# Top-2 expert feed-forward: dense over all eight experts, or over token-expert pairs sorted by expert

**Trace summary.** The page is one execution under the profiler, slowest core; times in us unless marked ns, Lnnn a source line. Parts: engine busy times, 40 slices in busy tenths (PEclk is TensorE's granted clock), DMA queues, the critical chain, the costliest instruction groups (busy, mean ns, idle before and its releaser), DMA issues. The chain is left out here.

```text
span 1882.0 us, 30927 instructions
## 1 busy us (share of the span) xinstructions
PE 1568.7 (83%) x10286; PEld 1266.2 (67%) x10286; DVE 1258.2 (67%) x2859; ACT 936.8 (50%) x2074; POOL 471.3 (25%) x465
## 2 busy tenths in 40 slices
PE   3899846999998588888988889999998599588886
PEld 3666425887877477766776758898886388455554
DVE  4677364656564687678776759777675755579786
ACT  1566523444442676668676755344343434255452
POOL 2111003656564422122121200000001331214433
PEclk9799777999999799999999989999999799699998
DMA  3322062555554400000000010000004200222110
GB/s 124 117 87 85 21 223 71 141 131 128 145 125 78 132 7 7 6 0 6 6 6 0 1 68 1 1 1 0 0 1 138 69 1 0 82 75 75 63 59 23
DMA packets 81168, 108.34 MB, mean 58 GB/s; under 512 B 13104, under 2 KB 75312, under 8 KB 78512
## 3 DMA queue, kind: packets, MB, share of 16 engines
q1 hardware_dynamic: 64256, 85.33, 13.6%
q0 software_dynamic: 12288, 16.79, 5.1%
q10 hardware_dynamic: 4528, 4.98, 0.8%
HBM read 66.68 MB, written 14.68 MB: 43 GB/s over the span
## 5 line engine op out<-in xcount | busy, mean ns | idle before, releaser
L926 DVE TENSOR_REDUCE a_nmax<-a_s 128x2 f32<-128x512 f32 x256 | 171.0, 685 | 94.3 <-PE a_s L841 94.0
L1112 ACT ACTIVATE a_probT<-a_t 128x512 f32<-128x512 f32 x256 | 151.8, 601 | 162.5 <-PE a_t L845 136.1
L578 POOL TENSOR_TENSOR a_k_hi<-a_k_hi,a_k_lo 64x256 fp32r<-64x256 f32 x128 | 93.3, 729 | 324.6 <-ACT a_k_hi L502 315.1
L841 PE MATMUL a_s<-a_ka,a_qa 48*128 48x256 f32 x512 | 123.8, 343 | 42.0 <-DVE a_nmax L926 21.5
L841 PEld LDWEIGHTS a_s<-a_ka,a_qa 48*128 48x128 f32 x512 | 78.9, 202 | 102.1 <-issue 55.4
L515 ACT ACTIVATE a_prob<-a_score,a_nmax 128x256 f32<-128x256 f32 x256 | 119.3, 473 | 50.1 <-DVE a_nmax L422 48.8
L422 DVE TENSOR_REDUCE a_nmax<-a_score 128x2 f32<-128x512 f32 x128 | 88.3, 690 | 74.7 <-PE a_score L298 72.8
L845 PE MATMUL a_t<-a_qa,a_ka 50*128 50x256 f32 x512 | 123.5, 340 | 2.2 <-DMA a_qa<-a_m_lo 1.2
L1583 POOL DMA_INDIRECT x_rows<-f_hn,f_scatter_row x64 | 109.6, 1713 | 29.9 <-issue 19.0
L524 ACT COPY a_probT<-a_T 128x512 f32<-128x512 f32 x128 | 75.2, 589 | 82.3 <-PE a_T L306 80.8
L1540 ACT ACTIVATE f_gate<-f_gate 128x512 f32<-128x512 f32 x64 | 38.3, 598 | 149.5 <-PE f_gate L1372 127.9
(11 more groups left out here) (335 smaller groups left out, 5009.2 us busy)
## 6 DMA issues: line engine op xcount, KB each, us to landing
area_odd<-in_L_experts SPq DMA_DIRECT2D x15, 1536.0 KB, 7.6
a_ctxT<-in_ctxT SPq DMA_DIRECT2D x64, 128.0 KB, 2.6
a_ka<-a_k_hi SPq DMA_DIRECT2D x128, 64.0 KB, 2.6
a_qa<-a_q_hi SPq DMA_DIRECT2D x128, 64.0 KB, 2.6
area_odd<-in_L_W SPq DMA_DIRECT2D x2, 3072.0 KB, 11.2
a_ka<-a_k_lo SPq DMA_DIRECT2D x64, 64.0 KB, 2.6
a_qa<-a_q_lo SPq DMA_DIRECT2D x64, 64.0 KB, 2.6
x_rows<-x_tok SPq DMA_DIRECT2D x1, 2048.0 KB, 7.6
```

The source lines that it names most:

```text
L578: nc.gpsimd.tensor_tensor(k_hi[other, h, :], k_hi[own, h, :].bitcast(F32), k_lo[own, h ^ 1, :].bitcast(F32), ALU.add).then_inc(sem["k_copy ...
L841: last_s = nc.tensor.matmul(ps_s[i][:, half, :], qa[rows, u % RING, j, half * P:(half + 1) * P], ka[rows, u % RING, j, :], start=True, sto ...
L926: nc.vector.tensor_reduce(nmax[:, u % 2, :, i * PPU + j], ps_s[i][:, :, :], AX.X, ALU.max, negate=True).then_inc(sem["nmax"], 1)
L1112: nc.scalar.activation(probT[:, t % NPT, i, :, :], ps_t[i][:, :, :], ACT.Exp).then_inc(sem["exp"], 1)
```

**Old kernel.**

| | before |
|---|---|
| median of 3 runs | 1884.03 us (1883.06 to 1896.45) |
| profiled execution, own time | 1883.76 us |
| its span in the profile | 1882.0 us |
| TensorE matmul busy | 1568.7 us (83%) |
| VectorE busy | 1258.2 us (67%) |
| ScalarE busy | 936.8 us (50%) |
| GpSimd busy | 471.3 us (25%) |
| mean granted TensorE clock | 0.928 |

**Computes.**

```python
logits = xf @ router_w.T                       # xf: layer-normalised tokens, 2048 x 256
probs = jax.nn.sigmoid(logits)
topw, sel = jax.lax.top_k(probs, 2)
topw = topw / (topw.sum(-1, keepdims=True) + 1e-20)
combine = jnp.sum(topw[:, :, None] * (sel[:, :, None] == jnp.arange(8)), axis=1)
h = jnp.square(jax.nn.relu(jnp.einsum('td,edw->tew', xf, W1e)))
y = jnp.einsum('tew,ewd->ted', h, W2e)
out = jnp.einsum('ted,te->td', y, combine)     # x = x + out
```

**Modification.** The stage no longer computes all experts for all tokens. It normalises all 16 tiles of 128 tokens, routes them, chooses two experts per token, and gives each of the 4096 token-expert pairs a slot in a list sorted by expert, each expert padded to whole tiles: 39 tiles at most. It writes the normalised rows to DRAM twice, inverts the slot table by matmul, and then for each tile gathers 128 rows by index from DRAM (GpSimd), transposes them, multiplies by the weights at an offset held in a register, always 512 wide, squares, transposes back, multiplies by the second matrix, and scatters the rows to DRAM. The next stage reads both rows of every token back and adds them to x with their shares. Core of the diff:

```diff
 def context_attention:
+            def take(f):
+                dve.wait_ge(sem[f"y{f}"], 32)
+                for i in range(2):
+                    for t in range(f * TB, (f + 1) * TB):
+                        xt = chip.x[:, t, :]
+                        last = nc.vector.scalar_tensor_tensor(xt, chip.pair_out[:, i, t, :], chip.share[:, i, t:t + 1], xt, ALU.mult, ALU.add)
+                    last.then_inc(sem["taken"], 1)
+                    dve.wait_ge(sem["taken"], 2 * f + i + 1)
...
             for f in range(2):
+                take(f)
                 stats(f)
                 norm(f)
             largest(0)
-            with dve.Fori(0, B - 2) as b:
+            for b in range(B - 2):
+                take(b + 2)
                 stats(b + 2)
...
+            for f in range(B):
+                for i in range(2):
+                    half = chip.y_rows[i * B * S:(i + 1) * B * S, :].rearrange("(t p) d -> p t d", p=P)
+                    act.dma_start(chip.pair_out[:, i, f * TB:(f + 1) * TB, :], half[:, f * TB:(f + 1) * TB, :]).then_inc(sem[f"y{f}"], 16)
             keep_hT(0)
 def top2_experts:
+    NP = 2 * TILES
+    NT = NP + E - 1
+    NROW, NZ, NQ = 6, 4, 2
+            # TensorE
+            def up(t, at):
+                pe.wait_ge(sem["rowsT_lo"], t + 1)
+                after(pe, sem["relu"], t - 1)
+                for kc in range(KC):
+                    for i, (h, W) in enumerate(three(rowsT_hi, rowsT_lo, W1_hi, W1_lo)):
+                        last = nc.tensor.matmul(ps_u[t % 2][:, :], h[:, t % NQ, kc, :], W[:, kc, bass.ds(at * (2 * P), FF)],
+                                                start=(kc == 0 and i == 0), stop=(kc == KC - 1 and i == 2))
+                last.then_inc(sem["up"], 1)
+            def transpose_y(t):
...
+            def down(t, at):
+                pe.wait_ge(sem["y_lo"], t + 1)
+                after(pe, sem["z"], t - 1)
+                for f in range(NFT):
+                    for i, (h, W) in enumerate(three(y_hi, y_lo, W2_hi, W2_lo)):
+                        last = nc.tensor.matmul(ps_z[t % 2][:, 0:D], h[:, t % NQ, f, :], W[:, bass.ds(at * (2 * D) + f * D, D)],
+                                                start=(f == 0 and i == 0), stop=(f == NFT - 1 and i == 2))
+                last.then_inc(sem["down"], 1)
...
+            rank()
+            invert()
+            pe.wait_ge(sem["table"], 1)
+            pe.wait_ge(sem["W_lo_pool"], POOL_PIECES)
+            pe.wait_ge(sem["W_lo_dve"], PIECES - POOL_PIECES)
+            transpose_rows(0)
+            for s in range(NT + 2):
+                if s < NT:
+                    at[s] = nc.tensor.value_load(unit[0:1, s:s + 1], min_val=0, max_val=10)
+                    up(s, at[s])
+                if s + 1 < NT:
+                    transpose_rows(s + 1)
+                if 1 <= s <= NT:
+                    transpose_y(s - 1)
+                if s >= 2:
+                    down(s - 2, at[s - 2])
+            # VectorE
+            for n in (POOL_PIECES, POOL_PIECES + 1):
+                low_weights(n)
+            choose(0)
...
+            choose(1)
+            shares()
+            ends = place_pairs()
...
+            tables(ends)
+            row_numbers()
+            for n in range(POOL_PIECES + 2, PIECES):
+                low_weights(n)
+            low_rows(0)
+            for s in range(NT + 1):
+                if s + 1 < NT:
+                    low_rows(s + 1)
+                if s < NT:
+                    square(s)
+                if s >= 1:
+                    low(s - 1)
+            # ScalarE
+            for s in range(NT + 2):
+                if s < NT:
+                    rectify(s)
+                if s + 1 < NT:
+                    keep_rows(s + 1)
+                if 1 <= s <= NT:
+                    high(s - 1)
+                if s >= 2:
+                    keep_z(s - 2)
+            # GpSimd
+            def gather(t):
+                after(pool, sem["rowsTp"], t - NROW + 1)
+                nc.gpsimd.indirect_dma_start(rows[:, t % NROW, :], None, chip.pair_rows,
+                                             bass.IndirectOffsetOnAxis(ap=token_row[:, t:t + 1], axis=0)).then_inc(gathered[t % NROW], 16)
+            def scatter(t):
+                pool.wait_ge(sem["z"], t + 1)
+                nc.gpsimd.indirect_dma_start(chip.y_rows, bass.IndirectOffsetOnAxis(ap=pair_row[:, t:t + 1], axis=0),
+                                             z[:, t % NZ, :], None).then_inc(scattered[t % NZ], 16)
+            for t in range(NROW):
+                gather(t)
+            for t in range(NT):
+                if t + NROW < NT:
+                    gather(t + NROW)
+                scatter(t)
```

More of the change, by code:

```diff
@@ L1990, in top2_experts @@
     E = len(WIDTHS)
[L1991 to L1994, removed]
+    FF = max(WIDTHS)
+    NFT = FF // P
+    NCH = sum(WIDTHS) // P
+    NP = 2 * TILES
+    NT = NP + E - 1
+    NROW, NZ, NQ = 6, 4, 2
+    PIECES = 12
+    POOL_PIECES = 5
+    EQ = 4
+    PAIRS = 2 * B * S
     with ExitStack() as ctx:
@@ L2011, in top2_experts @@
[L2011 to L2028, removed]
@@ L2030, in W2_hi @@
-        def W2_hi(c0, c1):
-            return w.W2_hi[:, c0:c1, :] if c1 <= own else W2_hi_rest[:, (c0 - own) * D:(c1 - own) * D].rearrange("p (f d) -> p f d", d=D)
+        stats = sb("stats", [P, TILES, 6])
+        mv = sb("mv", [P, TILES, 2])
+        veps = sb("veps", [P, TILES])
+        rstd = sb("rstd", [P, TILES])
+        hn = sb("hn", [P, TILES, D])
+        hT = chip.spare_words.rearrange("p (q k s) -> p q k s", q=2, k=KC)
+        W2_hi = sb("W2_hi", [P, NCH * D], F32R)
+        route = sb("route", [P, 384])
@@ new lines, in top2_experts @@
+        ones = sb("ones", [P, P])
+        score = sb("score", [P, TILES, E])
+        key = sb("key", [P, TILES, E])
+        rest = sb("rest", [P, TILES, E])
+        best = sb("best", [P, 2, TILES])
+        keymax = sb("keymax", [P, 2, TILES])
+        onehot = sb("onehot", [P, 2, TILES, E])
+        both = sb("both", [P, TILES, E])
+        total = sb("total", [P, TILES])
+        inv = sb("inv", [P, TILES])
+        count = [sb(f"count{i}", [P, 8 + TILES, E]) for i in range(2)]
+        above = sb("above", [P, E, TILES])
@@ new lines, in top2_experts @@
+        span = [sb(f"span{i}", [P, 4 + E]) for i in range(2)]
+        pos = sb("pos", [P, TILES, E])
+        prod = sb("prod", [P, 2, TILES, E])
+        slot = sb("slot", [P, NP])
+        slot_int = sb("slot_int", [P, NP], I32)
+        digit_int = sb("digit_int", [P, 2, NP], I32)
+        digit = sb("digit", [P, 2, NP])
+        col = sb("col", [P, NP, P], F32R)
+        tile_of = sb("tile_of", [P, NP, 2, NT], F32R)
+        owned = sb("owned", [P, NT])
+        pair = sb("pair", [P, NT])
@@ new lines, in top2_experts @@
+        pair_row = sb("pair_row", [P, NT], U32)
+        token_row = sb("token_row", [P, NT], U32)
+        ended = sb("ended", [P, NT, E])
+        expert = sb("expert", [P, NT])
+        over = sb("over", [P, NT])
+        wide = sb("wide", [P, NT])
+        unit = sb("unit", [P, NT], I32)
+        rows = hn[:, 0:NROW, :]
+        rowsT_hi, rowsT_lo = (sb(f"rowsT_{n}", [P, NQ, KC, P], F32R) for n in ("hi", "lo"))
+        relu = sb("relu", [P, NQ, FF])
+        sq = sb("sq", [P, NQ, FF])
+        y_hi, y_lo = (sb(f"y_{n}", [P, NQ, NFT, P], F32R) for n in ("hi", "lo"))
@@ new lines, in top2_experts @@
+        z = sb("z", [P, NZ, D])
+        ps_T = [pb(f"T{i}", [P, GN]) for i in range(2)]
+        ps_u = [pb(f"u{i}", [P, FF]) for i in range(2)]
+        ps_y = [pb(f"y{i}", [P, NFT, P]) for i in range(2)]
+        ps_z = [pb(f"z{i}", [P, BANK]) for i in range(2)]
+        ps_score = ps_z[0][:, 0:TILES * E].rearrange("p (t e) -> p t e", e=E)
+        ps_rank, ps_total = (ps_z[1][:, k * P:(k + 1) * P].rearrange("p (t e) -> p t e", e=E) for k in range(2))
+        ps_pair = ps_y[0][:, :, :].rearrange("p f s -> p (f s)")[:, 0:2 * NT].rearrange("p (k t) -> p k t", k=2)
@@ new lines, in top2_experts @@
+        sem = stage_semaphores(nc, chip, stage,
+                   "consts cleared stats aggr veps rstd hn saved hTp hT routed score top both rank W_hi W_lo_pool W_lo_dve col pair rows table "
+                   "gathered0 gathered1 gathered2 gathered3 gathered4 gathered5 rowsTp rowsT rowsT_lo up relu sq yTp y_hi y_lo down z "
+                   "scattered0 scattered1 scattered2 scattered3")
+        gathered = [sem[f"gathered{k}"] for k in range(NROW)]
+        scattered = [sem[f"scattered{k}"] for k in range(NZ)]
@@ new lines, in top2_experts, with _ @@
+        block = ctx.enter_context(nc.Block())
+        @block.sync
+        def _(sp):
+            sp.dma_start(route[:, :], chip.route_dram).then_inc(sem["consts"], 16)
+            sp.wait_ge(sem["cleared"], 1)
+            sp.dma_start(chip.pair_rows[PAIRS:PAIRS + P, :], z[:, 0, :]).then_inc(sem["saved"], 16)
+            for g in range(GROUPS):
+                sp.wait_ge(sem["hn"], g + 1)
```

(286 more changed lines are left out.)

149 lines of the change are left out of this document (65 added, 84 removed).

**Outcome.** Run time went down by 4.6%.

| | before | after |
|---|---|---|
| median | 1888.14 us (4 runs) | 1799.70 us (4 runs, 1797.48 to 1803.97) |
| profiled execution, own time | 1883.76 us | 1798.71 us |
| its span | 1882.0 us | 1796.9 us |
| TensorE matmul busy | 1568.7 us | 1442.5 us |
| VectorE busy | 1258.2 us | 1158.8 us |

The changed kernel takes 0.9535 of the time of before, 95% interval 0.9502 to 0.9569: 88 us less.

A forecast was written before the change was run, and what follows sets the result against it. TensorE was taken to bound the old stage and the new loop. Prelude 51, loop 159, drain 8 and next stage 12, less the old stage's 305, gave -75 us: 1809 us, range 1772 to 1848.

The forecast's parts named there:

- TensorE bounds the loop: In the loop of 39 expert tiles: TensorE's matmuls and transposes set the pace, 3.8 us a tile before register loads.
- the nearest other engine: In the loop: GpSimd, with a gather of 1.09 and a scatter of 1.71 plus issue gaps, 3.3 us a tile.
- The strongest rival: Loop paced by register loads, address arithmetic or GpSimd's queue: 6.5 us a tile, 254 us, kernel 1904; chance of slower 0.05.
- only fewer matmuls shorten the stage: In the old 305 us expert stage: TensorE is the bound, and 1,728 main matmuls become 702.
- The loop term: Thirty-nine tiles: 147 us of matmuls and transposes, 159 us with register loads and addressed weights.
- Six transposes: In each loop tile: 0.16 us apiece, taking the tile from 2.8 to 3.8 us.
- The register loads and addressed weights: In each loop tile: a guessed 0.3 us, taking the loop from 147 to 159 us.
- the predicted 2.8: In each loop tile: 6 matmuls of 512 columns and 12 of 256 at 0.155 us each, 2.8 us.
- The prelude term: Before the first tile: normalisation 14, short dependent steps 11, wide comparisons and weight remainders 18, waits 8; together 51 us.
- 8 us for all waits: In the prelude: VectorE's waits for router, inversion and first gather, 8 us, with TensorE nearly idle.
- The drain and the next stage: After the loop: last scatter and drain add 8 us; readback and additions in the next stage add 12.
- The additions, put at 0.48 us each: In the next stage: 32 additions enter VectorE's chain, 15 us with the first read, partly hidden, so 12.

**Why the prediction held, and which terms were mis-sized.**

The main cause of the 88 us is that the experts are computed only for the tokens that chose them: 702 main matmuls instead of 1,728, with a like cut in the squares and remainders and a larger one in the additions. The stage falls from 304.8 to 208.3 us, the next stage gives back 12.8, and 83.7 us are left. The rest lies in stages that were not changed. In the profiled pair those ahead were 7.6 us shorter, within their spread from run to run, and those behind 6.2 us longer: 412.5 us before and 418.7 after. In the traces of the experiments the stages behind took 414.5 to 418.6 us with the sorted stage and 412.4 with the dense one, so a few us may be a cost of the change; no run shows why.

- **TensorE bounds the loop.** Predicted, and shown: with a fourth product added to every expert multiplication, six matmuls a tile more, the loop grew by 36.5 us, 0.94 us a tile, the whole price of these matmuls. GpSimd's gather and scatter, named as the nearest other engine at 3.3 us a tile, need 1.03 and 0.98 us with 0.3 of issue gaps, 2.3 us. The 3.3 was taken from an earlier stage whose scatter accumulates and takes 1.71 us. The strongest rival, a loop at 6.5 us a tile paced by register loads or GpSimd's queue, did not come: a tile took 3.48 us.
- **Fewer matmuls were not enough by themselves.** The forecast said that only fewer matmuls shorten the stage. Where the dense kernel was cut to one product of three, 576 main matmuls, its stage fell only to 243.5 us, with VectorE busy for 216 of them. Sorting also cuts VectorE's rows: it was busy for 110 us in the new stage's 208, where the dense stage had 222 in 305. The prediction did not count this cut; in the dense run, which lacks it, VectorE was the bound.
- **The loop term was 159 us and measured 140.** Two prices in it were too high. Six transposes were put at 0.16 us each, the mean of 32 in the old stage; the first eight of those had run at a granted clock of 0.50 and taken 1.97 us, each later eight 1.04. In the loop six took 0.57 us together, 0.095 each, at a granted clock of 1.00: 15 us too much over 39 tiles. The register loads and addressed weights, guessed at 0.3 us a tile, cost nothing: with a constant offset the loop was 140.7 us against 141.0, 12 us too much. Against these stand main matmuls at 2.91 us a tile for the predicted 2.8 (+4 us) and a slow start and an emptying pipeline of some 5 us. On transposes the Trainium skill (TensorE: Matmul & The Clock Gate, PE-mode transpose) gives about 275 ns in a kernel's context for one of 128x128 in bfloat16; the float32 records here agree, with a mean of 273 ns, but the step from one to the next is a third of it, and the step is what a loop pays.
- **The prelude term was 51 us and measured 59.7.** The step that failed summed VectorE's instructions and left 8 us for all waits, with TensorE nearly idle. TensorE was busy for 29.8 of the 60 us and set the pace up to the scores: transposes and router matmuls took some 5 us for each of four groups at half clock, 1.2 GHz. From 1116.6 until 1136.2, 29 us into the stage, they ran one behind the other with 0.8 us of waiting. VectorE's own stretch was also mis-sized: eight normalisations beside GpSimd's weight remainders took 8.83 us. But with GpSimd moved behind them they took 2.83 us, and the prelude shortened by only 1.6 us, as VectorE then waited 12.2 us for the scores instead of 6.8. So the half-clock chain on TensorE is what the sum lacked; what it would take at full clock, no run shows.
- **The drain and the next stage, 8 and 12 us, measured 8.3 and 12.8.** With readback and additions left out, the next stage fell to 49.7 us, against 49.9 in the kernel before. The 12.8 us are the wait for the first rows, 5.2 us (1315.5 to 1320.7), and a batch pace of 6.18 us set by VectorE, with one wait of 0.88 us for GpSimd, where TensorE had set 5.07. The additions, put at 0.48 us each, took 1.79 us for four; the row that was named for the 0.48 has two in 0.88.

The sum came out 9 us too small in gain because a loop 19 us too dear stood against a prelude 9 us too cheap. The measured time lies in the range, but not for having sized each term: that it came within 9 us is in part luck, since the two errors had opposite signs.

**What to carry to other kernels.**

Price a loop by the steps between instruction starts, in a stretch at the clock that the loop will have, not by busy time over a short group or by record length. The sparse form paid here because it cut rows on every engine near the bound, and its price is a serial prelude, a drain and a readback: 60, 8 and 13 us against 165 us gained in the loop (305 - 140). In such a prelude, read which engine's chain reaches the decisive result last; it was TensorE, at half clock, though VectorE had most of the work.

**What the runs showed of the hardware.**

Weight offsets from registers loaded on TensorE for each tile cost next to nothing: the loop took 141.0 us with them and 140.7 without. Eight normalisations of 128x256 on VectorE took 8.83 us beside GpSimd's elementwise work in SBUF and 2.83 us without it. The Trainium skill (SBUF — State Buffer, Who interferes with whom) describes the port pair that these two engines share as an exclusive lock, held for a whole instruction. The durations are in line with that: the longest normalisation took 2.46 us, where the median was 0.41 and GpSimd's three instructions beside it took 7.11 together. A plain scatter of 128 rows of 1 KB held GpSimd for 0.98 us on average, the accumulating one of an earlier stage for 1.71. TensorE stayed at a granted clock of 0.50 over 19.6 us in which transposes and 8-column matmuls kept it busy for 18.8, and the mean granted clock over the loop was 0.99.
